# Other hand-overs in the narrow-head attention phases: longer lags, more softmax buffers, output products beside the scores, earlier norms

**Trace summary.** How to read it: one execution, slowest core, us unless ns; L and a number is a source line. 1 busy time by engine, 2 the same in 40 slices (tenths; PEclk the granted TensorE clock), 3 DMA queues, 4 the chain that set the end, 5 groups by cost and what they waited for, 6 DMA issues and landing times. The chain is left out here.

```text
span 5510.0 us, 105948 instructions
## 1 busy us (share of the span) xinstructions
PE 4755.4 (86%) x31986; PEld 3208.6 (58%) x31986; DVE 2870.5 (52%) x6863; ACT 3002.0 (54%) x8008; POOL 2066.3 (38%) x2361
## 2 busy tenths in 40 slices
PE   8788888888699999988788886777768888999999
PEld 5356655666467666664455554444445556777777
DVE  5445555555433343445455553888867773333333
ACT  1266666666478777751355553555545554444444
POOL 0166766667422122210455554455545550000000
PEclk9999999999899999999788887898879899999999
DMA  5611111111100000018322220000001101000000
GB/s 171 210 44 50 46 45 46 44 51 44 41 16 18 14 19 16 19 50 259 126 77 76 76 75 24 17 20 23 21 28 30 33 25 47 8 11 8 11 8 8
DMA packets 245853, 268.84 MB, mean 49 GB/s; under 512 B 46587, under 2 KB 210696, under 8 KB 245384
## 3 DMA queue, kind: packets, MB, share of 16 engines
q1 hardware_dynamic: 225160, 258.02, 15.4%
q10 hardware_dynamic: 20480, 8.40, 0.6%
HBM read 159.39 MB, written 106.97 MB: 48 GB/s over the span
## 5 line engine op out<-in xcount | busy, mean ns | idle before, releaser
L1320 POOL TENSOR_TENSOR att_ex<-att_ex,att_rc 128x616 f32<-128x616 f32 (+1 forms) x384 | 554.4, 1444 | 536.3 <-DVE att_rc L1677 536.2
L448 POOL TENSOR_TENSOR att_pr<-att_ex,att_rc 128x308 f32<-128x308 f32 x512 | 386.7, 757 | 850.9 <-DVE att_rc L929 850.9
L1393 ACT ACTIVATE att_pT<-att_psT 77x1024 f32<-77x1024 f32 (+1 forms) x384 | 391.4, 1019 | 445.7 <-PE att_psT L1499 445.5
L2126 ACT ACTIVATE moe_u<-moe_ps,moe_b 128x512 f32<-128x512 f32 x512 | 346.9, 688 | 440.4 <-PE moe_ps L2159 433.5
L1499 PEld LDWEIGHTS att_psT<-att_ident,att_ex 128*77 128x77 f32 (+1 forms) x3072 | 373.2, 158 | 259.1 <-issue 205.8
L1670 DVE TENSOR_REDUCE att_sm<-att_ex 128x8 f32<-128x616 f32 (+1 forms) x384 | 357.7, 932 | 303.2 <-ACT att_ex L1387 302.1
L2167 PEld LDWEIGHTS moe_ps<-moe_w,moe_u 128*128 128x128 f32 x4096 | 477.3, 192 | 60.7 <-issue 60.7
L1490 PE MATMUL att_psS<-att_k_bd,att_qT 32*128 32x308 f32 (+1 forms) x1536 | 389.2, 589 | 135.4 <-DVE att_sc L1662 130.3
L1499 PE MATMUL att_psT<-att_ident,att_ex 128*77 128x128 f32 (+1 forms) x3072 | 469.7, 301 | 28.1 <-ACT att_pT L1393 26.2
L1387 ACT ACTIVATE att_ex<-att_sc 128x616 f32<-128x616 f32 (+1 forms) x384 | 317.4, 827 | 295.6 <-POOL att_sc L1314 148.7
L2167 PE MATMUL moe_ps<-moe_w,moe_u 128*128 128x128 f32 x4096 | 477.8, 275 | 0.0
(11 more groups left out here) (232 smaller groups left out, 9275.1 us busy)
## 6 DMA issues: line engine op xcount, KB each, us to landing
shifted_scores<-pos_stage SPq DMA_DIRECT2D x256, 312.0 KB, 4.1
att_p_sb<-shifted_scores SPq DMA_DIRECT2D x128, 623.5 KB, 3.9
att_x_raw<-x SPq DMA_DIRECT2D x64, 256.0 KB, 3.2
att_x_res<-x SPq DMA_DIRECT2D x64, 256.0 KB, 2.8
x<-att_h SPq DMA_DIRECT2D x48, 256.0 KB, 3.0
x<-att_x_new SPq DMA_DIRECT2D x32, 256.0 KB, 2.4
att_kvT<-in_ctxT SPq DMA_DIRECT2D x48, 154.0 KB, 2.4
pos_xi<-in_x ACTq DMA_DIRECT2D x128, 32.0 KB, 3.7
```

The costliest lines, as they stand in the source:

```text
L448: nc.gpsimd.tensor_tensor(pr[:, i % NB, :].rearrange("p (h k) -> p h k", h=G), ex[:, i % NB, :].rearrange("p (h k) -> p h k", h=G), over(r ...
L1320: nc.gpsimd.tensor_tensor(ev, ev, over(rc[:, u % 2, :], 2, keys), ALU.mult).then_inc(probs.sem, 1)
L1393: nc.scalar.activation(pT[:, u % 2, :], psT[0:keys, :], ACT.Copy).then_inc(p_copied.sem, 1)
```

**Timings so far.**

| | before |
|---|---|
| median of 3 runs | 5541.38 us (5540.28 to 5543.79) |
| the profiled execution: its time, its span | 5511.85 us, 5510.0 us |
| mean granted TensorE clock, share of full speed | 0.927 |
| busy share of the span: TensorE, weight load | 86%, 58% |
| busy share of the span: VectorE, ScalarE, GpSimd | 52%, 54%, 38% |
| att2, att3, att4, read from where their score products run | about 2650 to 3400, 3430 to 4050, 4060 to 4560 us |

**Task.**

```python
# att2: cross-attention with relative positions, then a feed-forward and two layer norms
content = jnp.einsum('bqhe,bkhe->bhqk', q_head + r_w_bias, k_head)
...
attn = jax.nn.softmax((content + pos_shift) * scale, axis=-1)
ctx = jnp.einsum('bhqk,bkhe->bqhe', attn, v_head)
attn_out = jnp.einsum('bqhe,hed->bqd', ctx, w_o)
h = _layer_norm(q + attn_out, ln1_g, ln1_b)
u = jax.nn.gelu(h @ ffn_w1 + ffn_b1)
y = u @ ffn_w2 + ffn_b2
return _layer_norm(h + y, ln2_g, ln2_b)
...
# att3 (self-attention, 128 keys) and att4 (cross-attention, 77 keys)
q = _ln(latents, sa_ln_g, sa_ln_b)
x = latents + _mha(q, q, sa_in_w, sa_in_b, sa_out_w, sa_out_b)
qc = _ln(x, ca_q_ln_g, ca_q_ln_b)
kv = _ln(tokens, ca_kv_ln_g, ca_kv_ln_b)
x = x + _mha(qc, kv, ca_in_w, ca_in_b, ca_out_w, ca_out_b)
```

**Patch.** The lags grow: the probabilities are transposed four or five steps after the scores and multiplied five or six steps after (the larger numbers in att2), the sum and the normalisation come two or three steps later, the exponential in att2 one step later, and the output product follows the heads by two steps. There are four buffers of lowered scores instead of two and eight of exponentials instead of four. With 77 keys the output product is written to free columns of a score bank instead of the shared bank, and the scores that use that bank next wait until it has been added to the residual. The order of the uses of the shared bank is new. The norms of x (and of the context) are made a turn earlier, and the feed-forward of att2 is spread differently over the turns; loads of x are issued up to three turns ahead, and two more turns lie outside the loop.

```diff
--- before.py
+++ after.py
...
-    T_LAG, O_LAG, EX = 3, 4, 4
+    E_LAG, S_LAG, T_LAG, O_LAG, W_LAG = (1, 3, 5, 6, 8) if pos is not None else (0, 2, 4, 5, 7)
+    SC, EX = 4, UN
+    beside = 2 * GK <= 2 * 512 - 2 * P
...
-    sc = sb("sc", [P, 2, HN * keys])
+    sc = sb("sc", [P, SC, HN * keys])
     ex = sb("ex", [P, EX, HN * keys])
-    mx = sb("mx", [P, 2, HN])
-    sm = sb("sm", [P, 2, HN])
-    rc = sb("rc", [P, 2, HN])
+    mx = sb("mx", [P, SC, HN])
+    sm = sb("sm", [P, SC, HN])
+    rc = sb("rc", [P, SC, HN])
...
-    uses = [("wo1", res_added, -1, 2)]
     if post:
-        uses.append(("hid0", ffn1_out, -2, 1))
-    uses.append(("v", v_copied, 0, 1))
-    if post:
-        uses.append(("hid1", ffn1_out, -2, 2))
-    uses.append(("wo2", res_added, -1, 3))
-    if ctx is not None:
-        uses.append(("cT", c_copied, 1, 1))
-    if post:
-        uses.append(("hid2", ffn1_out, -2, 3))
-    uses.append(("xT", x_copied, 1, 1))
-    if post:
-        uses.append(("hid3", ffn1_out, -2, 4))
-    uses += [("wo3", res_added, -1, 4), ("k", k_copied, 1, 1), ("q", q_copied, 1, 1)]
-    if post:
-        uses.append(("out", z_made, -2, 1))
-    uses.append(("wo0", res_added, 0, 1))
-    if post:
-        uses.append(("yT", y_copied, -1, 1))
+        uses = [("xT", x_copied, 1, 1), ("out", z_made, -3, 1), ("k", k_copied, 1, 1), ("yT", y_copied, -2, 1),
+                ("hid0", ffn1_out, -2, 1), ("q", q_copied, 1, 1), ("hid1", ffn1_out, -2, 2), ("hid2", ffn1_out, -2, 3),
+                ("v", v_copied, 1, 1), ("hid3", ffn1_out, -2, 4)]
+    elif beside:
+        uses = [("xT", x_copied, 1, 1), ("cT", c_copied, 1, 1), ("k", k_copied, 1, 1), ("q", q_copied, 1, 1),
+                ("v", v_copied, 1, 1)]
+    else:
+        uses = [("xT", x_copied, 1, 1), ("wo1", res_added, -1, 2), ("k", k_copied, 1, 1), ("wo2", res_added, -1, 3),
+                ("q", q_copied, 1, 1), ("wo3", res_added, -1, 4), ("v", v_copied, 1, 1), ("wo0", res_added, 0, 1)]
...
+    def a_out(j):
+
+        return psS[(j + 1) % 2][:, GK:GK + P] if beside else psM[:, 0:P]
+
+    def due(j, lag):
+
+        k = j - lag
+        return (None, None) if k % 2 else ((0, k // 2) if k >= 0 else (-1, (k + UN) // 2))
...
             def body(T):
                 for j in range(UN):
                     lower(T, j)
-                    normalise(T, *back(j, 1))
-                    if j == 0 and ctx is not None:
-                        root(T, 1, c_stats, c_st[:], c_root)
-                        norm(T, 1, c_st[:], c_raw[:], c_nrm[:], c_root, c_normed, c_turned, 1)
-                    if j == 1 and pre:
-                        root(T, 1, x_stats, x_st[:], x_root)
-                    if j == 2 and pre:
-                        norm(T, 1, x_st[:], x_raw[:], x_nrm[:], x_root, x_normed, x_turned, 1)
-                    if j == 4 and bo is not None and T.has(0):
+                    normalise(T, *back(j, S_LAG))
+                    if pre and j == 4:
+                        root(T, 2, x_stats, x_st[:], x_root)
+                    if pre and j == 5:
+                        norm_x(T, 2)
+                    if ctx is not None and j == 6:
+                        root(T, 2, c_stats, c_st[:], c_root)
+                    if ctx is not None and j == 7:
+                        norm_ctx(T, 2)
...
             def body(T):
                 for j in range(UN):
                     copy_probs(T, *back(j, T_LAG))
-                    if j == 3:
+                    if post and j == 3:
+                        copy_y(T, -2)
+                    if post and j >= 4:
+                        bias_hidden(T, -2, j - 4)
+                    if beside and not post and j == 3:
+                        spread_k(T, 1)
+                    exponential(T, *back(j, E_LAG))
+                    copy_heads(T, *back(j, O_LAG))
+                    if j == 0:
                         copy_x(T, 1)
-                    if j == 5:
+                    if j == 1:
+                        copy_ctx(T, 1)
+                    if j == 2 and (post or not beside):
+                        spread_k(T, 1)
+                    if j == 4:
                         copy_q(T, 1)
-                    exponential(T, j)
-                    copy_heads(T, *back(j, O_LAG))
-                    if j == 2:
-                        copy_ctx(T, 1)
-                    if post and j < FF:
-                        bias_hidden(T, -2, j)
-                    if post and j == FF - 1:
+                    if post and j == 7:
                         activate(T, -2)
-                    if j == 4:
-                        spread_k(T, 1)
-                    if post and j == 7:
-                        copy_y(T, -1)
 
...
+                    if beside:
+                        rd, rb = due(u + 6, W_LAG + 1)
+                        if rd is not None and T.has(rd + d - 1):
+                            wait(pe, res_added, T, rd + d - 1, rb + 1)
...
-            def out_product(T, d, b):
-                if T.has(d):
+            def out_product(T, d, b, j):
+                if d is not None and T.has(d):
                     wait(pe, o_copied, T, d, b + 1)
-                    bank_free(pe, T, f"wo{b}")
-                    pe.matmul(psM[:, 0:P], oT[:, b % 2, :], wo[:], start=True, stop=True).then_inc(woed.sem, 1)
+                    if beside:
+                        wait(pe, left, T, 0, j)
+                        wait(pe, res_added, T, d, b)
+                    else:
+                        bank_free(pe, T, f"wo{b}")
+                    pe.matmul(a_out(j), oT[:, b % 2, :], wo[:], start=True, stop=True).then_inc(woed.sem, 1)
...
             def body(T):
                 for j in range(UN):
+                    if beside:
+                        out_product(T, *due(j, W_LAG), j)
                     scores(T, (j + 1) // UN, (j + 1) % UN)
                     turn_probs(T, *back(j, T_LAG))
+                    if not beside:
+                        out_product(T, *due(j, W_LAG), j)
+                    if post and j == 1:
+                        ff_out(T, -3)
+                    if post and j == 3:
+                        turn_y(T, -2)
+                    if post and j >= 4:
+                        hidden(T, -2, j - 4)
+                    if beside and not post and j == 3:
+                        the_keys(T, 1)
+                    heads(T, *back(j, O_LAG))
                     if j == 0:
-                        out_product(T, -1, 1)
+                        turn_x(T, 1)
                     if j == 1:
-                        values(T, 0)
-                    if j == 2:
-                        out_product(T, -1, 2)
-                    if j == 3:
-                        turn_x(T, 1)
+                        turn_ctx(T, 1)
+                    if j == 2 and (post or not beside):
+                        the_keys(T, 1)
                     if j == 4:
-                        out_product(T, -1, 3)
-                    if j == 5:
                         queries(T, 1)
                     if j == 6:
-                        out_product(T, 0, 0)
-                    if post and j == 7:
-                        turn_y(T, -1)
-                    heads(T, *back(j, O_LAG))
-                    if j == 2:
-                        turn_ctx(T, 1)
-                    if post and j < FF:
-                        hidden(T, -2, j)
-                    if j == 4:
-                        the_keys(T, 1)
-                    if post and j == 5:
-                        ff_out(T, -2)
+                        values(T, 1)
 
...
-            def residual(T, d, b):
-                if T.has(d):
+                    wait(dve, probs, T, d, u + 1 - SC)
+                    v.reciprocal(rc[:, u % SC, :], sm[:, u % SC, :]).then_inc(summed.sem, 1)
+
+            def residual(T, d, b, j):
+                if d is not None and T.has(d):
...
-                    v.tensor_tensor(h[:, T.par(d), b, :], psM[:, 0:P], x_res[:, T.par(d), b, :], ALU.add).then_inc(res_added.sem, 1)
+                    v.tensor_tensor(h[:, T.par(d), b, :], a_out(j - 1), x_res[:, T.par(d), b, :], ALU.add).then_inc(res_added.sem, 1)
...
             def body(T):
                 for j in range(UN):
+                    if j == 7:
+                        copy_v(T, 1)
+                    if post and j == 2:
+                        close_ff(T, -3)
                     largest(T, j)
-                    total(T, *back(j, 1))
-                    if post and j == 6:
-                        close_ff(T, -2)
-                    if j % 2 == 0:
-                        residual(T, 0 if j == 6 else -1, (j // 2 + 1) % QUAD)
+                    total(T, *back(j, S_LAG))
+                    residual(T, *due(j, W_LAG + 1), j)
                     subtract(T, j)
-                    invert(T, *back(j, 1))
-                    if pre and j in (0, 1):
-                        if j == 0 and T.has(1):
-                            wait(dve, x_in_s, T, 1, 16)
```

(155 more changed lines are left out.)

1 line of the change is left out of this document (added).

**After the run.** Faster: a run takes 2.9% less time than it did.

The change makes the kernel faster: 5375.25 us median (5356.21 to 5403.77, 4 runs) against 5540.83 (4 runs), a ratio of 0.971 with a 95% interval of 0.9657 to 0.9764. The profiled execution took 5360.32 us, its span is 5358.2 us, and its mean granted clock is 0.945. TensorE is busy 88% of the span, VectorE 53%.

A forecast was written before the change was run, and what follows sets the result against it. No engine was taken as full: TensorE's shared-bank waits held att2, nearly full VectorE att3, score-bank waits att4. Gains of 80 + 40 + 40 + 10 - 15 = 155 us gave 5390 us, range 5260 to 5500.

The forecast's parts named there:

- 80 us of waits in att2: In the 77-key phase with a feed-forward, most of TensorE's hand-over waits through the shared bank should go: 80 us.
- 40 each in att3 and att4: 128-key phase: 40 us of VectorE's idle time closed; second 77-key phase: 40 us from four score buffers and a later sum.
- 10 of clock: TensorE's granted clock should rise a little with fewer gaps: 10 us of gain.
- 15 for filling: Longer lags and early norms lengthen filling and draining, some 5 us in each of three phases: 15 us back.
- 117.6 us: In att2, TensorE's waits for spread keys 38.3, copied yT 36.7 and head outputs 42.6 us, about 2.5 us each.
- the step that the forecast saw between every producer and its consumer: In att2, the change puts a full step between each shared-bank producer and its consumer; most of 117.6 us should go.
- the limit of 67 us: In att3 the change can close at most VectorE's idle 5.4 us in 50, 67 us over 620; 40 taken.
- the named cause: In att4 the scores wait for a score bank VectorE has not yet lowered, 91.7 us; loosening it gains 40 us.
- The feared loop: New in-order positions make a loop, 0.6 us more in each of 384 steps, 230 us, near 5620 us; slower 0.14.

**Why the forecast time was right, and its reasons were not.**

The main cause of the 0.971 is that two hand-overs got a step of their own between producer and reader, in a new order of work round the shared bank. Putting back one of them in att2, a wait for the spread keys, took that phase from 727 to 791 us, against 788 before the change; putting back the other in att3, the residual added in the step of its output product, took that phase from 552 to 625 us, against 632 before. Together that is 137 of the 168 us by which the three phases fell. The longer softmax lags and the added buffers are not the cause: the changed kernel with the old softmax lags and buffers, the output product left at its new place, took 5308.5 us (0.960 of before), against 5375.25 (0.971) with the new ones.

**The total.** 5390 us was forecast, 5375 measured, 155 us of gain against 166. That the total fits is luck: the terms were wrong in opposite directions. They were 80 us of waits in att2, 40 each in att3 and att4 and 10 of clock, less 15 for filling; in the profiled executions the phases fell by 62, 80 and 26 us. The filling was not measured apart.

**att2: right place, wrong account.** The forecast took TensorE's waits as the price: the queries for the spread keys, the output product for the copied yT (the transposed input of the feed-forward) and for the copied heads. Its sum, 117.6 us, counts one gap twice. The weight load's wait for the heads, 42.6 us, and the matmul's wait for yT, 36.7 us, are the same idle time of some 2.5 us a turn, as the weight load and matmul of one output product show (2906.56 here, 2906.59 below), so the gaps came to about 75 us:

```profile
2906.56 0.30 PEld L1521 LDWEIGHTS att_psM<-att_wo,att_oT 128*128 128x128 f32 x2 [2.70 <-ACT att_oT L1400]
```

The gaps at the keys and at yT did go. But the step that the forecast saw between every producer and its consumer was missing at the output product: its second heads end only in the step before it, and it now waits 60.8 us for their copy. So TensorE's idle time fell only from 152 to 143 us, 9 us where 80 were forecast. The gain is TensorE's busy time, 636 to 584 us, at a granted clock of 0.81 before and 0.89 after: the clock term of 10 us was too small by a factor of five, in att2 alone. It should have been read from what follows a gap. TensorE in att2 before the change, in order of time (start, length, instructions, and in brackets the idle time ahead):

```profile
2903.00 1.10 PE L1499 MATMUL att_psT<-att_ident,att_ex 128*77 128x128 f32 x8
2906.59 0.46 PE L1521 MATMUL att_psM<-att_wo,att_oT 128*128 128x128 f32 x2 [2.49 <-ACT att_yT L1439]
2906.98 0.81 PE L1513 MATMUL att_psO<-att_pT,att_v_sb 77*32 77x128 f32 x16
2907.88 2.05 PE L1579 MATMUL att_psM<-att_yT,att_w 128*128 128x512 f32 x2
2909.86 1.40 PE L1490 MATMUL att_psS<-att_k_bd,att_qT 32*128 32x308 f32 x4
2911.18 1.99 PE L1499 MATMUL att_psT<-att_ident,att_ex 128*77 128x128 f32 x8
...
2916.42 0.79 PE L1490 MATMUL att_psS<-att_k_bd,att_qT 32*128 32x308 f32 x4
2917.14 1.10 PE L1499 MATMUL att_psT<-att_ident,att_ex 128*77 128x128 f32 x8
```

After a wait of 2.49 us the same eight transposes take 1.99 us instead of 1.10, four score products 1.40 instead of 0.79: the level of 1.2 GHz in place of 2.4. A run shows the price: with one wait for the spread keys put back, 2.2 us a turn, att2 went from 727 to 791 us, 54 of the 64 us in TensorE's busy time, and its clock was 0.81 again. The Trainium skill (TensorE: Matmul & The Clock Gate, "A second HAM failure mode: psum-queue depth-cycling") tells of a kernel that cycles through PSUM banks in each iteration, where short idles between groups of matmuls come often enough to make the clock swing between its two levels; this trace agrees, with 1.99 us for 1.10 behind the wait of 2.49 us.

**att3: twice the forecast.** The failed step is the limit of 67 us, of which 40 were taken: it was read from one 50 us stretch in which VectorE idled 5.4 us. Over the phase VectorE idled 119 of 632 us, so the stretch was a busy one; 47 remain after the change. The hand-over that mattered was not in the forecast: with the residual put back into the step of its output product, in att3 alone, the phase went from 552 to 625 us, and VectorE waited 66.7 us for output products, for which it had no wait on the list of the changed kernel. VectorE runs its instructions in the order of the program, so the residual held up the taking out of the scores behind it: TensorE's wait for that grew from 31.3 to 67.2 us. Moving the residual alone, in the old kernel, made att3 slower, 679 us for 632: in the old order of the shared bank the key projection then waited for the residual, 31.7 us. So the later residual pays only with what else the change brought, by this trace the new order.

**att4: the named cause fell.** Four score buffers and a later sum were to loosen the wait for a score bank, for 40 us of 68 us idle. That figure too was read from one stretch; over the phase TensorE idled 95 us before the change and 77 after it. A later sum alone on the kernel before, with four buffers, made att4 slower, 539 us for 517, and the whole took 5554.0 us. The 26 us by which att4 fell are not clear of its spread: the same new code took 490, 522 and 552 us in three executions, the old code 517 us in two. The change gained and lost here: the scores' wait for a score bank fell from 33.3 to 0.2 us, but the output product comes right behind the second heads, and TensorE waits 47.1 us there. With the product one step later att4 took 441 us, the whole 5281.9; with the old softmax lags, which also leave that copy more time, att4 took 441 us too.

**The feared loop** of 0.6 us a step, for 5620 us, did not come: all three phases got shorter in the profiled execution. A new wait came, of 60.8 and 47.1 us, but for the copy of the heads that the output product reads, not at the residual's hold on the score bank.

**Open.** The free columns for the output product and the earlier norms were not undone alone, so their shares are not known. The kernel before had two gaps of some 2.5 us a turn in att2, and the run with one wait put back has only one, so the shares of the spread keys and of yT are not told apart. The exponentials and sums put back to their old steps and two score buffers, with the other lags left long, took 5534.75 us; nearly all of that loss lies in att2 and att4, at clocks of 0.83 and 0.72. The output product's wait for the copied heads grew to 74.4 us in att2 and came in longer pieces in att4, 1.3 us on average for 0.9, but why the clock in att4 fell so far is not shown.

**What to carry to other kernels.**

Where engines run in order and share one bank, give each use of it a step for its reader and reorder the uses as a whole; moving one reader alone (5576 us against 5529 beside it) or deepening the pipeline elsewhere (5554 us against 5535) lost time. When lags are lengthened, check the consumer that was left where it was. Price a TensorE gap with the slow matmuls that follow it, read an engine's idle time from the whole phase, not from one slice, and do not add a weight load's wait to that of its matmul.

**What the runs showed of the hardware.**

A gap of 1.49 us can be followed by some 20 us at the lower clock, and such a spell can go on while TensorE waits for nothing. In att4 of the changed kernel eight transposes take 1.49, then 1.99 us, and 1.10 again at 4120.93 us, with no wait between:

```profile
4098.10 0.46 PE L1553 MATMUL att_psS<-att_wo,att_oT 128*128 128x128 f32 x2 [1.49 <-ACT att_oT L1422]
4098.49 0.79 PE L1518 MATMUL att_psS<-att_k_bd,att_qT 32*128 32x308 f32 x4
4099.20 1.49 PE L1527 MATMUL att_psT<-att_ident,att_ex 128*77 128x128 f32 x8
...
4114.94 1.99 PE L1527 MATMUL att_psT<-att_ident,att_ex 128*77 128x128 f32 x8
...
4120.93 1.10 PE L1527 MATMUL att_psT<-att_ident,att_ex 128*77 128x128 f32 x8
```

The length of a gap does not decide alone. In att2 of the same execution a gap of 1.33 us is followed by slow transposes, one of 1.31 us, 11 us later, by fast ones:

```profile
2911.15 0.46 PE L1553 MATMUL att_psS<-att_wo,att_oT 128*128 128x128 f32 x2 [1.33 <-ACT att_oT L1422]
...
2912.52 1.99 PE L1527 MATMUL att_psT<-att_ident,att_ex 128*77 128x128 f32 x8
...
2922.24 0.46 PE L1553 MATMUL att_psS<-att_wo,att_oT 128*128 128x128 f32 x2 [1.31 <-ACT att_oT L1422]
...
2923.35 1.10 PE L1527 MATMUL att_psT<-att_ident,att_ex 128*77 128x128 f32 x8
```

Such spells differ between executions. The same code of att4 took 490, 522 and 552 us in three kernels that differ only in other phases, with TensorE idle for 77, 74 and 68 us and clocks of 0.91, 0.84 and 0.78. The changed kernel's four times spread over 48 us (5356 to 5404); with the output product one step later, which takes its waits for the copied heads away, four times spread over 15 us (5271.76 to 5286.68). That the waits make the spread is likely but not shown.
